# A mixture of experts with an inverse list: slots gather and scatter their rows, counts inside the expert loop, a linear recurrence and one block product at the end

### What is the reference?

```python
# B=2 sequences, N=2048 tokens each, D=192, E=8 experts, hidden 768
h = token_rows + positions + segment_rows
h = h + attention(layernorm(h))            # 12 causal heads
x = layernorm(h)
probs = softmax(x @ Wg + bg); top_p = max(probs); comb = one_hot(argmax(probs)) * top_p
ffn_out = einsum(gelu(x @ W1[e] + b1[e]) @ W2[e] + b2[e], comb)
v = clip(ffn_out @ Wv + bv, -3, 3)
scores = sigmoid(x @ Wm + bm)
mask = scores >= the 204th largest score of the sequence
# diagonal of (T - i)^-1, T tridiagonal with diagonal v and off-diagonals 1:
# a[n] = d[n] - 1/a[n-1] forward, b[n] = d[n] - 1/b[n+1] backward, d = v - i,
# G[n] = 1/(a[n] + b[n] - d[n])
feats = clip(stack([G.re, G.im]) * mask, -10, 10)
out = h + ffn_out + bk_scale * (feats @ Wo + bo)
```

### What was edited?

`route`, `experts` and `finish` become one function, `tail`, in one block. While the mixing stage still runs, the normed rows and the residual rows are stored by token in `x_rows`, 448 words to a row (192 normed, 64 of them again, 192 residual). A product of one-hot matrices on TensorE gives for each slot row its token's row and its top probability (the inverse list). Each slot gathers its rows with one indirect DMA by that list and scatters its finished rows by token: 192 values that hold residual plus weighted expert output, and the clipped potential as a 193rd. Unfilled rows go to spare rows. The expert weights are laid out in 6 parts per expert and partition, and the first four are loaded as soon as the table of experts is ready. VectorE counts one group of 128 tokens in each of the slots 4 to 35, so both sequences are counted there. Each partition then holds 16 neighbouring tokens; the continued fraction is run as the linear recurrence s[n+1] = d[n] s[n] + s[n-1] on twice 26 rounds, 8 lanes of 2 tokens for each sequence, with one reciprocal at the end. The features are turned once and multiplied with a block matrix of 65 x 6144 words, loaded during the expert loop, in 12 matmuls of 512 columns; VectorE adds them to the rows read back.

The diff, cut to its core (all removed lines of the three functions are left out; they stand above):

```diff
+                for q in range(NQ):
+                    at = slice(q * QUAD, (q + 1) * QUAD)
+                    b, t = divmod(q * QUAD, TB)
+                    first = b * BROWS + PAD + t * P
+                    here = slice(first, first + QUAD * P)
+                    sp.wait_ge(dve_done, q * DVE3 + 1 + START)
+                    sp.dma_start(io["x_rows"][here, 2 * P:2 * P + D].rearrange("(t p) d -> p t d", p=P), H[:, at, :]).then_inc(mem["x_stored"], 16)
+                    sp.wait_ge(xq_kept, q + 1 + START)
+                    sp.dma_start(io["x_rows"][here, 0:D].rearrange("(t p) d -> p t d", p=P), XN2[:, at, :]).then_inc(mem["x_stored"], 16)
...
+def count_above(dve, mem, above, ranked, n):
+    b, j = divmod(n, TB)
+    if n:
+        dve.wait_ge(ranked, n)
+    dve.tensor_scalar(above[:, :], mem["score_all"][:, b, :], mem["score2"][:, b, j:j + 1], None, ALU.is_gt, ALU.add,
+                      accum_out=mem["rank"][:, n:n + 1]).then_inc(ranked, 1)
...
+LEN, WARM = 2, 24
+SPAN = TB
+WIN = SPAN + 2 * WARM
+ROUNDS = WARM + LEN
+LANES = SPAN // LEN
+BL = B * LANES
+EDGE, SEED = 1e9, 1e-12
+BLOCKS = B * TB
+FEATS = 2 * BLOCKS
+OUTS = NT * D // 512
+W_AT = {7 + 4 * n: n for n in range(4)}
+WPARTS = 6
...
+                def weights(s):
+                    e = sp.value_load(mem["tile_expert"][0:1, s:s + 1], min_val=0, max_val=E - 1)
+                    if s >= DEEP:
+                        sp.wait_ge(biased, s - DEEP + 1)
+                    sp.dma_start(w[:, s % DEEP, :].rearrange("p (k n) -> p k n", k=WPARTS),
+                                 io["experts"][bass.ds(e, 1), :, :, :].rearrange("o k p n -> (o p) k n")).then_inc(w_in[s % DEEP], 16)
...
+                sp.wait_ge(table_ready, 1)
+                weights(0)
+                weights(1)
...
+                for s in range(DEEP, SLOTS):
+                    weights(s)
+                    if s in W_AT:
+                        cols = slice(W_AT[s] * NT * D // 4, (W_AT[s] + 1) * NT * D // 4)
+                        sp.dma_start(blocks[:, cols], io["feature_blocks"][:, cols]).then_inc(blocks_in, 16)
+                for u in range(2):
+                    sp.wait_ge(y_out[u], 16 * len(range(u, SLOTS, 2)))
+                for b in range(B):
+                    sp.dma_start(vt[:, b, :], token_rows("y_rows", b)[:, :, D:D + 1].rearrange("p j o -> p (j o)"), allow_slow_non_contiguous=True).then_inc(v_in, 16)
+                sp.wait_ge(edge_out, 32)
+                for b in range(B):
+                    sp.wait_ge(v_in, 32)
+                    sp.dma_start(io["potential"][b * BROWS + PAD:b * BROWS + PAD + S, :].rearrange("(p j) o -> p (j o)", p=P), vt[:, b, :]).then_inc(v_out, 16)
+                sp.wait_ge(v_out, 32)
+                for b in range(B):
+                    src = bass.AP(tensor=io["potential"].tensor, offset=b * BROWS + PAD - WARM, ap=[[SPAN, P], [1, WIN]])
+                    sp.dma_start(win[:, b, :], src).then_inc(win_in, 16)
+                for n in range(4):
+                    b, part = divmod(n, 2)
+                    sp.dma_start(Y[:, 8 * n:8 * n + 8, :], token_rows("y_rows", b)[:, 8 * part:8 * part + 8, 0:D]).then_inc(y_in[n], 16)
+                for n in range(OUTS // 2):
+                    sp.wait_ge(row_ready, 2 * n + 2)
+                    b, part = divmod(n, OUTS // 4)
+                    dst = out[b].rearrange("(p j) d -> p (j d)", p=P)
+                    sp.dma_start(dst[:, 1024 * part:1024 * part + 1024], flat[:, 1024 * n:1024 * n + 1024]).then_inc(stored, 16)
+                sp.wait_ge(stored, 16 * (OUTS // 2))
...
+                def gather(s):
+                    if s >= DEEP:
+                        pool.wait_ge(t_full, s - DEEP + 1)
+                        pool.wait_ge(y_ready, s - DEEP + 1)
+                    pool.indirect_dma_start(xs[:, s % DEEP, :], None, io["x_rows"][:, :],
+                                            bass.IndirectOffsetOnAxis(source[:, s:s + 1], 0)).then_inc(x_in[s % DEEP], 16)
...
+                pool.wait_ge(slot_ready, 1)
+                pool.tensor_tensor(sends[:, :, 1, :], in_slot[:, :, :], top_p[:, :].unsqueeze(2).broadcast_to([P, NT, SLOTS]), ALU.mult).then_inc(top_sent, 1)
+                pool.wait_ge(mem["x_stored"], 16 * (3 * NQ + 9))
+                pool.wait_ge(source_ready, 1)
+                for s in range(DEEP):
+                    gather(s)
+                pool.wait_ge(index_ready, 1)
+                for s in range(SLOTS):
+                    pool.wait_ge(y_ready, s + 1)
+                    pool.indirect_dma_start(io["y_rows"][:, :], bass.IndirectOffsetOnAxis(index[:, s:s + 1], 0), ys[:, s % 2, :], None).then_inc(y_out[s % 2], 16)
+                    if s + DEEP < SLOTS:
+                        gather(s + DEEP)
...
+                def turn(s):
+                    pe.wait_ge(x_in[s % DEEP], 16 * (s // DEEP) + 16)
+                    if s >= 2:
+                        pe.wait_ge(t_ready, s - 1)
+                    pe.transpose(tbank(s)[:, 0:P], xs[:, s % DEEP, 0:P], ident[:, :])
+                    pe.transpose(tbank(s)[:, P:2 * P], xs[:, s % DEEP, P:2 * P], ident[:, :]).then_inc(t_full, 1)
...
+                pe.wait_ge(slot_ready, 2)
+                pe.wait_ge(top_sent, 1)
+                for t in range(NT):
+                    if t % QUAD == 0:
+                        pe.wait_ge(line_ready, t // QUAD + 1)
+                    mm = pe.matmul(inverse, in_line[:, t, :], sends[:, t, :, :].rearrange("p a s -> p (a s)"), start=t == 0, stop=t == NT - 1)
+                mm.then_inc(sent, 1)
...
+                pe.wait_ge(g_ready, 1)
+                pe.transpose(PSB[0:FEATS + 1, 7, 0:P], g[:, :], ident[:, :]).then_inc(gT_full, 1)
+                pe.wait_ge(gT_ready, 1)
+                pe.wait_ge(blocks_in, 64)
+                for n in range(OUTS):
+                    if n >= 7:
+                        pe.wait_ge(row_ready, n - 6)
+                    pe.matmul(PSB[:, n % 7, :], gT[:, :], blocks[:, 512 * n:512 * n + 512], start=True, stop=True).then_inc(feat_full, 1)
...
+                k.chain(dve, dve.tensor_copy(dest[:, :], dest_f[:, :]))
+                k.chain(dve, dve.tensor_scalar(slot_i[:, :], dest[:, :], 7, None, ALU.logical_shift_right))
+                k.chain(dve, dve.tensor_copy(slot_f[:, :], slot_i[:, :]))
+                dve.tensor_tensor(in_slot[:, :, :], lines[:, 0:SLOTS].unsqueeze(1).broadcast_to([P, NT, SLOTS]),
+                                  slot_f[:, :].unsqueeze(2).broadcast_to([P, NT, SLOTS]), ALU.is_equal).then_inc(slot_ready, 1)
+                k.chain(dve, dve.scalar_tensor_tensor(out=line_f[:, :], in0=slot_f[:, :], scalar=float(-P), in1=dest_f[:, :], op0=ALU.mult, op1=ALU.add))
+                dve.wait_ge(slot_ready, 1)
+                dve.tensor_tensor(sends[:, :, 0, :], in_slot[:, :, :], token[:, :].unsqueeze(2).broadcast_to([P, NT, SLOTS]), ALU.mult).then_inc(slot_ready, 1)
+                for q in range(NQ):
+                    at = slice(QUAD * q, QUAD * q + QUAD)
+                    dve.tensor_tensor(in_line[:, at, :], lines[:, :].unsqueeze(1).broadcast_to([P, QUAD, P]),
+                                      line_f[:, at].unsqueeze(2).broadcast_to([P, QUAD, P]), ALU.is_equal).then_inc(line_ready, 1)
                 dve.wait_ge(sT_full, 1)
...
+                dve.wait_ge(sent, 1)
+                dve.tensor_copy(source[:, :], inverse[:, 0:SLOTS]).then_inc(source_ready, 1)
+                k.chain(dve, dve.scalar_tensor_tensor(out=pad[:, :], in0=inverse[:, 0:SLOTS], scalar=0.0, in1=spare[:, :], op0=ALU.is_equal, op1=ALU.mult))
+                dve.tensor_tensor(index[:, :], pad[:, :], inverse[:, 0:SLOTS], ALU.add).then_inc(index_ready, 1)
+                dve.tensor_copy(tp[:, :], inverse[:, SLOTS:2 * SLOTS]).then_inc(tp_ready, 1)
...
+                def rows_out(s):
+                    dve.wait_ge(down_done, s + 1)
+                    if s >= 2:
+                        dve.wait_ge(y_ready, s - 1)
+                        dve.wait_ge(dve_done, dotted[s - 2])
+                    dve.tensor_tensor(yb[:, s % 2, :], ybank(s), w[:, s % DEEP, ATB2:ATB2 + D], ALU.add).then_inc(biased, 1)
+                    dve.wait_ge(biased, s + 1)
+                    dotted.append(k.on(dve.tensor_tensor_reduce(prod[:, s % 2, :], yb[:, s % 2, :], wv[:, :], 1.0, 0.0, ALU.mult, ALU.add, vraw[:, s:s + 1])))
...
+                    k.chain(dve, dve.tensor_scalar(vlow[:, s:s + 1], vraw[:, s:s + 1], tp[:, s:s + 1], bv[:, 0:1], ALU.mult, ALU.add))
                     if s >= 2:
                         dve.wait_ge(y_out[s % 2], 16 * (s // 2))
+                    k.on(dve.tensor_scalar(ys[:, s % 2, D:D + 1], vlow[:, s:s + 1], -V_MAX, V_MAX, ALU.max, ALU.min))
+                    clipped.append(k.n)
+                    dve.wait_ge(dve_done, k.n)
+                    dve.scalar_tensor_tensor(out=ys[:, s % 2, 0:D], in0=yb[:, s % 2, :], scalar=tp[:, s:s + 1], in1=xs[:, s % DEEP, 2 * P:2 * P + D],
```

(149 more changed lines are left out.)

386 lines of the change are left out of this document (131 added, 255 removed).

### Where does the old version spend its time?

The page is one execution under the profiler, slowest core; times in us unless marked ns, Lnnn a source line. Parts: engine busy times, 40 slices in busy tenths (PEclk is TensorE's granted clock), DMA queues, the critical chain, the costliest instruction groups (busy, mean ns, idle before and its releaser), DMA issues. The chain is left out here.

```text
span 1333.2 us, 19272 instructions
## 1 busy us (share of the span) xinstructions
PE 964.9 (72%) x6955; PEld 507.9 (38%) x6955; DVE 878.9 (66%) x2058; ACT 557.2 (42%) x825; POOL 307.6 (23%) x379
## 2 busy tenths in 40 slices
PE   3978899889888988888888986886019999920000
PEld 3763223223222322322222224775019999920000
DVE  3848878888888898887788741324661111159987
ACT  6121435656656675674467883222003333300000
POOL 5431212124213223313400001000621111135100
PEclk9875868989989999997899997566559999975555
DMA  6451102102201211220300000000339999921003
GB/s 142 121 164 55 45 25 64 45 2 74 84 21 45 89 45 31 80 67 19 114 12 2 2 2 5 0 0 0 128 140 321 330 327 336 332 57 56 15 0 96
DMA packets 64683, 116.49 MB, mean 87 GB/s; under 512 B 19701, under 2 KB 50890, under 8 KB 59218
## 3 DMA queue, kind: packets, MB, share of 16 engines
q1 hardware_dynamic: 58114, 102.05, 23.0%
q0 software_dynamic: 6480, 13.28, 3.8%
HBM read 88.43 MB, written 26.85 MB: 86 GB/s over the span
## 5 line engine op out<-in xcount | busy, mean ns | idle before, releaser
L738 DVE TENSOR_REDUCE piece_max<-PSB 128x1 f32<-128x512 f32 (+2 forms) x960 | 519.9, 604 | 93.9 <-PE PSB L656 50.5
L711 ACT ACTIVATE probs<-PSB 128x1024 f32<-128x1024 f32 x480 | 414.4, 896 | 267.3 <-PE PSB L676 264.7
L656 PE MATMUL PSB<-KT,QT 48*128 48x512 f16 (+2 forms) x960 | 303.2, 378 | 71.1 <-DVE piece_max L738 52.6
L676 PE MATMUL PSB<-QT,KT 50*128 50x512 f16 x960 | 285.3, 367 | 6.5 <-ACT probs L711 6.0
L692 PE MATMUL PSB<-probs,VG 128*32 128x512 f32 (+3 forms) x1920 | 240.4, 574 | 0.3 <-POOL probs L633 0.3
L656 PEld LDWEIGHTS PSB<-KT,QT 48*128 48x128 f16 x960 | 78.0, 95 | 341.0 <-DVE piece_max L738 276.3
L633 POOL TENSOR_SCALAR_AFFINE_SELECT probs<-probs 128x512 f32<-128x512 f32 x96 | 60.9, 634 | 401.0 <-ACT probs L711 401.0
L1163 ACT ACTIVATE hidden<-PSB,expert_w 128x128 f32<-128x128 f32 x234 | 64.8, 375 | 120.1 <-PE PSB L1134 120.1
L676 PEld LDWEIGHTS PSB<-QT,KT 50*128 50x128 f16 x960 | 77.1, 96 | 49.7 <-ACT probs L711 45.1
L659 PE MATMUL PSB<-masks,mask_rows 64*128 64x128 bf16 x384 | 86.2, 234 | 0.0
L1143 PE MATMUL PSB<-expert_w,hidden 128*128 128x192 f32 x468 | 82.6, 326 | 0.0
(11 more groups left out here) (233 smaller groups left out, 1250.5 us busy)
## 6 DMA issues: line engine op xcount, KB each, us to landing
expert_w<-in_experts SPq DMA_DIRECT2D x39, 1251.0 KB, 7.9
rope<-in_rope SPq DMA_DIRECT2D x24, 512.0 KB, 3.7
parts<-rotated_split SPq DMA_DIRECT2D x48, 256.0 KB, 2.3
QT<-parts SPq DMA_DIRECT2D x144, 32.0 KB, 1.8
KT<-parts SPq DMA_DIRECT2D x144, 32.0 KB, 1.9
xs<-sorted_x SPq DMA_DIRECT2D x39, 96.0 KB, 5.5
sorted_y<-ys POOLq DMA_DIRECT2D x39, 96.0 KB, 6.3
out_h<-out_rows SPq DMA_DIRECT2D x8, 384.0 KB, 2.6
```

The lines of the kernel that those rows point to most:

```text
L656: mm = pe.matmul(bank[:, 0:w], QT[at, r % 2, pr, q0:q0 + P], KT[at, r % 2, pr, k0:k0 + w], start=True, stop=kc != c)
L676: mm = pe.matmul(sbank(pr)[:, par, q0:CH], KT[at, r % 2, pr, j * P:(j + 1) * P], QT[at, r % 2, pr, c * CH + q0:(c + 1) * CH], start=True, ...
L711: act.activation(probs[:, step % NBUF, 2 * pr:2 * pr + 2, q0:CH], sbank(pr)[:, :, q0:CH], ACT.Exp, scale=1.0 / HD ** 0.5).then_inc(p_full, 1)
L738: dve.tensor_reduce(tops[:, h * CT + qt, kc:kc + 1], ring(item)[:, 0:piece_width(c, qt, kc)], AX.X, ALU.max).then_inc(ring_free, 1)
```

### How long did it take before?

| what | value |
|---|---|
| time, median of 3 runs | 1338.31 us (1334.74 to 1343.03) |
| the profiled execution | 1334.91 us, its span 1333.2 us |
| PE busy | 964.9 us, 72% of the span |
| DVE busy | 878.9 us, 66% |
| ACT busy | 557.2 us, 42% |
| POOL busy | 307.6 us, 23% |
| DMA | 116.49 MB, mean 87 GB/s |

### What was predicted before the run?

TensorE was taken to set the pace only in the expert stage, with little DMA free, and a chain of gathers and VectorE steps to end the span. 1338 - 28 - 88 + 15 gave about 1237 us, 8 in 10 between 1207 and 1268.

### What happened to the run time?

The edit saved 5.5% of the run time.

The changed kernel takes 1268.03 us (median of 4 runs, 1259.94 to 1279.14) against 1340.21 us before, measured beside it: a ratio of 0.9446 with a 95% interval of 0.938 to 0.9512 (one disturbed run is left out of the ratio). The profiled execution took 1259.94 us, its span is 1258.2 us.

The account below looks back on a forecast made before the run.

Parts of the forecast that it names:

- The front, 28 us less: Ahead of the experts: the first expert matmul should start near 967 us instead of about 995, 28 us less.
- the one-hot work, the 32 products and the first gather: Ahead of the experts: new one-hot work, 32 small matmuls at the low clock and one gather, about 17 us allowed.
- the wait up to 985 us: Ahead of the experts: TensorE waits from 960 to 985 us for the scatter, which goes.
- late first weights: Ahead of the experts: the late first weights go, along with the 32 scatters and the re-load.
- The tail, 69 us left: After the experts: a chain of about 157 us shrinks to 69 us, 88 us less.
- last rows and scatter: In the tail: the last rows and their scatter take 5 us of the 69.
- single-word reads and windows: In the tail: single-word reads and windows take 13 us of the 69.
- the 26 rounds: In the tail: 26 rounds of three operations, wider than the 174 ns of 16 elements, take 21 us.
- other small steps: In the tail: other small steps take 12 us of the 69.
- the block product: In the tail: twelve 512-column matmuls, four times the 417 ns each, take 18 us if some run faster.
- The experts, 15 us more: Expert stage: counts of 2346 ns in 32 slots, a gather of 448 words and little free DMA add 15 us.
- The way to be slower: Expert stage: counts, evictions and the waiting gather do not overlap TensorE; slot 7.5 us, kernel near 1345; chance of slower 0.02.

### Why was the prediction right in its direction and 31 us short?

The measured outcome, 1268.03 us and 0.9446 of the time, lies at the upper edge of the range that was given (1207 to 1268). It is the sum of two large gains and one loss. From the last output rows to the end the kernel went from 156.9 to 63.5 us, and from the routing to the first output rows from 80.0 to 51.2 us; the expert stretch between them grew from 171.3 to 223.2 us. The main cause of the gain is the shorter tail. Its parts went from 64.1 and 17.4 us (until the last rows were gathered by token; then the last products, residual and bias) to 13.1 us of scatter and reads for both, from 46.2 to 24.9 us (the continued fraction) and from 29.2 to 25.5 us (the features): -68.4, -21.3 and -3.7 us, together the 93.4.

In the part of 64.1 us both GpSimd, which gathered, and VectorE had work to its end. Its window (stretch, length, busy us and instructions of PE, PEld, DVE, ACT and POOL, granted clock, DMA share, GB/s), and the per-token step of VectorE that takes up the gathered rows (busy us, mean ns, idle time before it):

```profile
1176.30:1240.40 64.10, 0.00 (x0) 0.00 (x0) 55.99 (x127) 0.00 (x0) 31.31 (x33) 0.53 0.21 57
L1311 DVE TENSOR_SCALAR AO<-VALL,top_p 128x192 f32<-128x192 f32 x32 | 10.3, 323 | 0.6 <-POOLq L1277 0.6
```

GpSimd's 32 gathers ended this part, but VectorE, with the counts of one sequence (37.5 us) and the per-token products, was busy in 56.0 of its 64.1 us and waited only 0.6 us for gathered rows. By the trace, then, the gain took both changes: the experts' rows leave by token, and the counts and potential products lie in the expert loop. No run made one without the other, so how the 68.4 us divide between them is not shown.

- *The front, 28 us less.* The size came out right, 28.8 us, and in part by luck. From the tokens' slot rows to the first expert matmul the kernel before took 58.7 us (937.5 to 996.2), the changed one 28.6 (934.0 to 962.6). For the one-hot work, the 32 products and the first gather 17 us were allowed; they took 26.7 (934.4 to 961.1), of which the products 13.9 and the gather 5.8. So what went was some 10 us longer than the forecast had it. It had put the wait up to 985 us down to the scatter. But the last scatter was issued at 977.3 us and GpSimd was done with the block at 982.5; what the end of the block waited for were VectorE's counts for the first sequence (start us, us):

```profile
985.06 2.35 DVE L927 TENSOR_SCALAR_CACHE_REDUCE above_a<-score_all,score 128x2048 f32<-128x2048 f32 x1
987.33 0.08 DVE L927 DVE_READ_ACCUMULATOR above_a<-score_all,score 128x1 f32 x1
987.70 1.28 ACT L1163 ACT_TABLE_LOAD   x1 [61.16 <-PEq L966]
988.54 0.34 SPq L1112 DMA_DIRECT2D xs<-sorted_x  x1
```

  Nor were late first weights a wait of their own: in both kernels TensorE's last wait ahead of the first expert matmul was for rows.
- *The tail, 69 us left.* It took 63.5 us. The terms: last rows and scatter 4.5 (5 forecast), single-word reads and windows 8.6 (13), the 26 rounds 18.6 (21), other small steps 10.9 (12), the block product 20.9 (18). Three lines of VectorE in the changed kernel make the rounds:

```profile
L1375 DVE TENSOR_TENSOR state<-step,carry 128x128 f32<-128x128 f32 x26 | 7.6, 292 | 0.9
L1371 DVE TENSOR_TENSOR step<-sends,state 128x64 f32<-128x64 f32 x26 | 5.8, 225 | 1.3 <-ACT sends L1237 0.5
L1373 DVE TENSOR_TENSOR carry<-state 128x64 f32<-128x64 f32 x26 | 5.7, 217 | 0.0
```

  They start 0.72 us apart (1209.0 to 1227.0 us in 25 steps). The five operations of 16 elements and less took about 1.07 us a round before, for 32 rounds.
- *The experts, 15 us more.* This is the step that failed: 51.9 us. The forecast put the cost on VectorE's counts and on the DMA engines' share. Neither set the pace by itself: VectorE had 3.8 us of work in a slot (145.9 us for 38) where 4.7 were forecast, and the DMA share was 0.85, against 0.89 before. The cause is the order of issue: the residual made the gathered rows live until a slot's output rows were written, so the gather of a slot was queued behind the output and the scatter of the slot four before it. Under the weight traffic it lands 5.8 us after its issue, and TensorE needs it two slots after that output, which makes a loop of 11.7 us for two slots, 5.86 us for one. With eight buffers for the rows instead of four the stretch took 186.1 us and the kernel 1230.35 us; with four buffers and the gather issued ahead of the scatter (the residual left out) 187.7 and 1233.5 us. Taking the counts out left the kernel at 1266.85 us, weights in one piece at 1262.7, rows of 256 words at 1259.91. So some 36 of the 51.9 us are the late gather, shown twice. The weights have their part in it through the landing time: with the weight loads of slots 4 to 38 left out a gather landed in 3.2 us, and the stretch took 173.6 us.
- *What the 15 us were worth.* With eight buffers the stretch is 14.8 us longer than before, about what was forecast, with TensorE waiting 12 to 16 us for weights at a DMA share of 0.94. Without the weight loads it was 173.6 us, 2.3 more than before, so the counts and the longer eviction are nearly free and the remaining loss is the DMA engines'. The 15 us fit half of the reasoning, the DMA engines, and not the counts. With eight buffers the engines were busy 0.94 for 309 GB/s, before 0.89 for 311: whether the smaller pieces of the weights or the added rows make the difference was not tried.
- *The way to be slower.* For the case of a slower kernel the forecast named the right mechanism, a gather that waits for the slot four before it, with a slot of 7.5 us. The slot took 5.87: the loop closes over two slots, so half of it falls on each. The figure could have been had ahead of the run: the trace before shows 5.5 to 7.1 us (medians) from issue to landing for rows on their way to and from the experts beside the weights, and with a second matrix of 2.0 us, output rows of 2 at the most, a scatter of about 1 and a turn of 0.6 that is, by an estimate, 11 to 13 us for two slots.

The Trainium skill, in "DMA: Bandwidth & Descriptors", section "Issuing engines are not separate DMA queues", says that DMAs issued by the scalar, sync or gpsimd engine run on the same 16 engines and interleave. The trace agrees: the gathers, issued by GpSimd, land in 5.8 us beside the weights that the sync engine issues, and in 3.2 us without them.

### What carries over to other kernels?

When a buffer gets a second reader later in the pipeline, its refill moves behind that reader. Follow the loop from that reader through the issue queue and the landing time under load to the next use, in the consumer's own instruction order, and divide by the slots that it spans; if that is over the slot time of the busiest engine, add buffers or issue the refill earlier. An engine that has time in its waits can take on work for nothing, as VectorE took 75 us of counts here. And where two engines fill a stretch, as gathers and counts did in the tail before, look at both before the gain is put down to one of them.

### What did the runs show of the hardware?

The time that a gather took to land depended little on its size and more on the weights beside it: 5.4 us for rows of 256 words, 5.8 for 448, and 3.2 for 448 with the weights gone.

The single-word reads of the potential, 4096 words each 772 bytes from the next, were cheap in this place. The lines of the DMA view of the changed kernel, 1195 to 1210 us:

```profile
DMA packets 5583, 0.90 MB, mean 60 GB/s; under 512 B 4736, under 2 KB 5551, under 8 KB 5583
...
v_tokens<-y_rows SPq DMA_DIRECT2D x2, 8.0 KB, 3.5
```

Two transfers of 8 KB landed in a median of 3.5 us. The Trainium skill says in "DMA: Bandwidth & Descriptors", section "Rules for kernel authors", that a strided last dimension becomes one descriptor for each element; the 4736 packets under 512 B, more than the 4096 words, fit that.

TensorE's clock stayed at its lower level through the whole block product:

```profile
L1221 PE MATMUL PSB<-H,gT 65*128 65x512 f32 x24 | 20.8, 1068 | 0.4 <-DVE gT L1409 0.4
```

From 1233.58 us on it worked for 20.85 us almost without a gap, with a granted clock of 0.50 (1.2 GHz) in the window 1232.70:1258.20. In the expert stretch the clock was 0.97 on average, and 1.00 in the three kernels in which TensorE hardly waited for rows (eight buffers, the gather ahead of the scatter, no weight loads). The product's 18 us in the forecast had counted on some of it running faster.
